# A graph network kernel on one core: small operands of VectorE's two-input passes placed in PSUM

**Profiler page.** How to read it: one execution, slowest core, us unless ns; L and a number is a source line. 1 busy time by engine, 2 the same in 40 slices (tenths; PEclk the granted TensorE clock), 3 DMA queues, 4 the chain that set the end, 5 groups by cost and what they waited for, 6 DMA issues and landing times.

```text
span 1455.1 us, 11938 instructions
## 1 busy us (share of the span) xinstructions
PE 544.0 (37%) x2429; PEld 403.1 (28%) x2429; DVE 808.2 (56%) x2053; ACT 309.3 (21%) x572; POOL 1093.3 (75%) x994
## 2 busy tenths in 40 slices
PE   0375555555454554121322112231212058544420
PEld 0143323333232333121222102221212057544420
DVE  4677555555555584665575655655654365444420
ACT  0142222222222222222222212222221122111100
POOL 5777777777777772887877875778878777777775
PEclk9997777777776776655566555655565555555555
DMA  1100000000000011111112111111100000000000
GB/s 25 46 14 19 13 19 19 19 19 19 19 19 18 19 31 34 64 55 57 63 42 70 63 42 49 43 57 57 46 14 30 31 7 11 11 11 11 11 11 9
DMA packets 43828, 44.16 MB, mean 30 GB/s; under 512 B 26257, under 2 KB 40458, under 8 KB 43786
## 3 DMA queue, kind: packets, MB, share of 16 engines
q1 hardware_dynamic: 12298, 32.89, 6.1%
q0 software_dynamic: 31488, 10.89, 4.4%
HBM read 26.52 MB, written 22.48 MB: 34 GB/s over the span
## 4 chain that ended last, share of the span: by engine, by line
POOL 66%; issue 21%; DMA 4%; DVE 3%; PE 3%; SPq 2%; ACT 0%; POOLq 0%; DVEq 0%; ACTq 0%
POOL y_ring L442 30%; POOL x_ring L442 24%; POOL out_dram L512 12%; DMA brow<-in_L_gnn_b_dram 2%; DMA y_ring<-y_by_slot,si_ring 1%; PE bank L712 1%; SPq L349 1%; PE bank L702 0%; PE bank L583 0%; DVE sc_in L1191 0%; DVE sc_out L1111 0%; SPq L334 0%; SPq L339 0%; SPq L340 0%; DMA y_by_slot<-j_y,j_i 0%
## 5 line engine op out<-in xcount | busy, mean ns | idle before, releaser
L442 POOL DMA_INDIRECT y_ring<-y_by_slot,si_ring x392 | 477.5, 1218 | 123.9 <-issue 122.7
L442 POOL DMA_INDIRECT x_ring<-in_x_dram,si_ring x196 | 210.7, 1075 | 59.7 <-issue 59.7
L442 POOL DMA_INDIRECT x_ring<-in_x_dram,di_ring x196 | 200.3, 1022 | 60.6 <-issue 60.3
L512 POOL DMA_INDIRECT out_dram<-o_ring,di_ring x196 | 199.4, 1018 | 61.1 <-issue 60.7
L1098 DVE TENSOR_SCALAR_CACHE_REDUCE hits<-bank,src 128x196 f32<-128x196 f32 x196 | 82.1, 419 | 168.5 <-PE bank L559 163.9
L666 PE MATMUL bank<-ident,x1d 128*128 128x128 f32 x196 | 43.9, 380 | 316.0 <-DVE x1d L1178 316.0
L666 PEld LDWEIGHTS bank<-ident,x1d 128*128 128x128 f32 x196 | 35.0, 201 | 319.2 <-issue 300.1
L712 PE MATMUL bank<-wf,ZT 128*128 128x32 f32 x392 | 87.9, 392 | 30.4 <-ACT ZT L935 30.4
L712 PEld LDWEIGHTS bank<-wf,ZT 128*128 128x128 f32 x392 | 88.1, 332 | 35.9 <-ACT ZT L935 35.9
L1189 DVE COPY si_ring<-slot_i 128x14 int32 (+1 forms) x24 | 4.3, 178 | 168.4 <-DMA y_ring<-y_by_slot,si_ring 168.4
L568 PE MATMUL bank<-ident,x_ring 128*128 128x128 f32 x98 | 26.9, 419 | 159.0 <-DMA x_ring<-in_x_dram,si_ring 154.1
(11 more groups left out here) (230 smaller groups left out, 1372.6 us busy)
## 6 DMA issues: line engine op xcount, KB each, us to landing
xin<-in_x_dram SPq DMA_DIRECT2D x13, 960.0 KB
out_dram<-od SPq DMA_DIRECT2D x13, 960.0 KB
y_by_slot<-T SPq DMA_DIRECT2D x28, 224.0 KB, 1.9
y_ring<-y_by_slot,si_ring POOLq DMA_INDIRECT x392, 2.3
x_ring<-in_x_dram,di_ring POOLq DMA_INDIRECT x196, 2.4
x_ring<-in_x_dram,si_ring POOLq DMA_INDIRECT x196, 2.4
out_dram<-o_ring,di_ring POOLq DMA_INDIRECT x196, 2.1
brow<-in_L_gnn_b_dram SPq DMA_DIRECT2D x1, 192.0 KB
```

The costliest lines, as they stand in the source:

```text
L442: nc.gpsimd.indirect_dma_start(out=ring, out_offset=None, in_=table, in_offset=bass.IndirectOffsetOnAxis(ap=idx[:, s, k:k + 1], axis=0), b ...
L512: nc.gpsimd.indirect_dma_start(out=out[:, :], out_offset=bass.IndirectOffsetOnAxis(ap=di_ring[:, s, k:k + 1], axis=0), in_=o_ring[:, s, k, ...
```

**Old kernel.**

- median of three runs: 1462.31 us
- the profiled execution's own span: 1455.1 us
- GpSimd (POOL) busy: 1093.3 us, 75% of the span
- VectorE (DVE) busy: 808.2 us, 56%
- TensorE (PE) busy: 544.0 us, 37%
- ScalarE (ACT) busy: 309.3 us, 21%
- chain that ended last: POOL 66%, issue 21%, DMA 4%, DVE 3%, PE 3%
- of it, the gathers into `y_ring`: 30%
- 700 to 1000 us: in each 100 us POOL is busy 72.0 to 80.5 us, DVE 57.2 to 59.8 us, PE 20.3 to 24.0 us
- 1200 to 1455 us (scatters): POOL 188.4 us, DVE 89.8 us

**Task.**

```python
# layer 0: an MLP on every edge, averaged at its target
msg = concat([x[dst], x[src] - x[dst]])
m = relu(relu(relu(msg @ W1 + b1) @ W2 + b2) @ W3 + b3) @ W4 + b4
x = layernorm(x + segment_sum(m, dst) / max(count, 1))

# layer 1: a Chebyshev filter with three terms
deg = segment_sum(edge_weight, dst)
dinv = where(deg > 0, rsqrt(deg), 0)
w_hat = -dinv[dst] * edge_weight * dinv[src]
prop = lambda v: segment_sum(w_hat[:, None] * v[src], dst)
Tx1 = prop(x)
Tx2 = 2 * prop(Tx1) - x
x = layernorm(x + relu(x @ W[0] + Tx1 @ W[1] + Tx2 @ W[2] + b))
```

**Change tried.** In the y stages the mask of the scan, the edge weights, the negated squared degree factors, and four of the row statistics are kept in PSUM banks 4, 5 and 7. Edge weights and degree factors are copied there once by VectorE. The statistics whose square root ScalarE takes stay in SBUF; the reciprocal reads them there and writes its result to PSUM. The transposes of the last stage use banks 1 and 3 in place of 4 and 5, with one more wait on TensorE ahead of that stage. The first and the last stage keep their operands in SBUF.

```diff
-        ZT_ps = [bank[4], bank[5]]
+        ZT_ps = [bank[1], bank[3]]
+        mk_ps = bank[4][:, 0:D * (C + 1)].rearrange("p (f t) -> p f t", t=C + 1)
+        w_ps = bank[5][:, 0:T]
+        nd2_ps = bank[5][:, T:2 * T]
+        st_ps = bank[7][:, 0:4 * R].rearrange("p (k r) -> p k r", r=R)
+        SUM1, RSTD1, SUM2, RSTD2 = range(4)
...
+            need(pe, v_dh, NK * 4 + 1)
             finish(0, 0)
...
-                nc.scalar.copy(mk[:, :, 1:C + 1],
+                m = mk_ps if stage else mk
+                nc.scalar.copy(m[:, :, 1:C + 1],
...
+                m = mk_ps if stage else mk
                 dve.tensor_tensor_scan(sc_out[:, :, :].rearrange("p f t -> p (f t)"),
+                                       m.rearrange("p f t -> p (f t)") if stage else
                                        mk[:, :, :].rearrange("p f t -> p (f t)"),
...
-            def norm_sum(at, rows, k, n, pn=P):
-                at.link(dve.tensor_reduce(st[0:pn, k, 0:n], rows, AX, ALU.add))
+            def norm_sum(at, rows, of, n, pn=P):
+                at.link(dve.tensor_reduce(of[0:pn, 0:n], rows, AX, ALU.add))
...
-            def invert(at, k, n, pn=P):
-                at.link(dve.reciprocal(st[0:pn, k, 0:n], st[0:pn, k, 0:n]))
+            def invert(at, o, of, n, pn=P):
+                at.link(dve.reciprocal(o[0:pn, 0:n], of[0:pn, 0:n]))
...
-                                  w_eff[:, bass.ds(c * C, C)].rearrange("p (o t) -> p o t", o=1)
+                                  w_ps[:, bass.ds(c * C, C)].rearrange("p (o t) -> p o t", o=1)
...
-                    dve.tensor_tensor(T1[:, cols, :], sums, over_f(ndinv2[:, cols], C), ALU.mult).then_inc(v_y2, 1)
+                    dve.tensor_tensor(T1[:, cols, :], sums, over_f(nd2_ps[:, cols], C), ALU.mult).then_inc(v_y2, 1)
...
-                norm_sum(at, xin[0:pn, 0:rn, :], 3, rn, pn)
-                centre(x1d[0:pn, 0:rn, :], xin[0:pn, 0:rn, :], 3, rn, pn).then_inc(v_dxc, 1)
+                norm_sum(at, xin[0:pn, 0:rn, :], sums_in, rn, pn)
+                centre(x1d[0:pn, 0:rn, :], xin[0:pn, 0:rn, :], sums_in, rn, pn).then_inc(v_dxc, 1)
...
-                invert(at, 4, rn, pn)
-                scaled(x1d[0:pn, 0:rn, :], x1d[0:pn, 0:rn, :], 4, rn, pn).then_inc(v_dx1, 1)
+                invert(at, st_ps[:, RSTD1, :], st[:, 4, :], rn, pn)
+                scaled(x1d[0:pn, 0:rn, :], x1d[0:pn, 0:rn, :], st_ps[:, RSTD1, :], rn, pn).then_inc(v_dx1, 1)
...
+            at.done(dve.tensor_copy(w_ps, w_eff[:, :]))
+            at.done(dve.tensor_copy(nd2_ps, ndinv2[:, :]))
+            dve.memset(mk_ps[:, :, 0:1], 0.0).then_inc(v_const, 1)
```

More of the change, by code:

```diff
@@ L736, in _, with deviation @@
             act.wait_ge(v_fill, 9)
-            def deviation(ss, n, pn=P):
-                return nc.scalar.activation(st[0:pn, ss, 0:n], st[0:pn, ss, 0:n], ACT.Sqrt, bias=epsc[0:pn, 0:1])
+            def deviation(of, n, pn=P):
+                return nc.scalar.activation(of[0:pn, 0:n], of[0:pn, 0:n], ACT.Sqrt, bias=epsc[0:pn, 0:1])
             def look(c, u, s):
@@ L858, in deviate_1 @@
                 need(act, v_dss, k + 1)
-                deviation(4, rn, pn).then_inc(a_dsd, 1)
+                deviation(st[:, 4, :], rn, pn).then_inc(a_dsd, 1)
             def move_x1T(w0, pn=P, banks=BANKS):
@@ L874, in deviate_2 @@
                 need(act, v_dss2, k + 1)
-                deviation(5, rn, pn).then_inc(a_dsd2, 1)
+                deviation(st[:, 5, :], rn, pn).then_inc(a_dsd2, 1)
             def both(i, k, stage):
@@ L926, in z_part @@
                 nc.scalar.copy(Z[s][:, :, 0:D], X1[:, bass.ds(c * C, C), :]).then_inc(a_z, 1)
-            act.wait_ge(v_const, 3)
+            act.wait_ge(v_const, 4)
             z_part(0, 0)
@@ L940, in finish @@
                 need(act, v_fss, c + 1)
-                deviation(7, C).then_inc(a_fsd, 1)
+                deviation(st[:, 7, :], C).then_inc(a_fsd, 1)
             for c in (2 * LOOPS - 2, 2 * LOOPS - 1):
@@ L1164, in _, with centre, norm_squares, scaled @@
             link(dve.tensor_tensor(j_i[:, :], tmp[:, 3:4], tmp[:, 2:3], ALU.add))
-            def norm_sum(at, rows, k, n, pn=P):
-                at.link(dve.tensor_reduce(st[0:pn, k, 0:n], rows, AX, ALU.add))
-            def centre(o, rows, k, n, pn=P):
-                return dve.scalar_tensor_tensor(out=o, in0=over_f(st[0:pn, k, 0:n], n), scalar=-1.0 / D, in1=rows,
+            def norm_sum(at, rows, of, n, pn=P):
+                at.link(dve.tensor_reduce(of[0:pn, 0:n], rows, AX, ALU.add))
+            def centre(o, rows, of, n, pn=P):
+                return dve.scalar_tensor_tensor(out=o, in0=over_f(of[0:pn, 0:n], n), scalar=-1.0 / D, in1=rows,
                                                 op0=ALU.mult, op1=ALU.add)
[L1173 to L1178, removed]
+            def norm_squares(sq, of, n, pn=P):
+                return dve.tensor_reduce(of[0:pn, 0:n], sq, AX, ALU.add)
+            def scaled(o, rows, of, n, pn=P):
+                return dve.scalar_tensor_tensor(out=o, in0=rows, scalar=RT32, in1=over_f(of[0:pn, 0:n], n),
                                                 op0=ALU.mult, op1=ALU.mult)
-            def invert(at, k, n, pn=P):
-                at.link(dve.reciprocal(st[0:pn, k, 0:n], st[0:pn, k, 0:n]))
+            def invert(at, o, of, n, pn=P):
+                at.link(dve.reciprocal(o[0:pn, 0:n], of[0:pn, 0:n]))
             def weigh(at, c, s, i, stage, ahead=True):
@@ L1197, in weigh, with dense_centre @@
                     cols = bass.ds(c * C, C)
-                    dve.tensor_tensor(T1[:, cols, :], sums, over_f(ndinv2[:, cols], C), ALU.mult).then_inc(v_y2, 1)
-            def dense_centre(at, k, pn=P, rn=R):
+                    dve.tensor_tensor(T1[:, cols, :], sums, over_f(nd2_ps[:, cols], C), ALU.mult).then_inc(v_y2, 1)
+            def dense_centre(at, k, pn=P, rn=R, sums_in=st_ps[:, SUM1, :]):
                 dve.wait_ge(s_xin, (k + 1) * 16)
-                norm_sum(at, xin[0:pn, 0:rn, :], 3, rn, pn)
-                centre(x1d[0:pn, 0:rn, :], xin[0:pn, 0:rn, :], 3, rn, pn).then_inc(v_dxc, 1)
+                norm_sum(at, xin[0:pn, 0:rn, :], sums_in, rn, pn)
+                centre(x1d[0:pn, 0:rn, :], xin[0:pn, 0:rn, :], sums_in, rn, pn).then_inc(v_dxc, 1)
             def dense_squares_1(k, pn=P, rn=R):
                 need(dve, a_dsq, k + 1)
-                norm_squares(sqd[0:pn, 0:rn, :], 4, rn, pn).then_inc(v_dss, 1)
+                norm_squares(sqd[0:pn, 0:rn, :], st[:, 4, :], rn, pn).then_inc(v_dss, 1)
             def dense_x1(at, k, pn=P, rn=R):
                 need(dve, a_dsd, k + 1)
-                invert(at, 4, rn, pn)
-                scaled(x1d[0:pn, 0:rn, :], x1d[0:pn, 0:rn, :], 4, rn, pn).then_inc(v_dx1, 1)
+                invert(at, st_ps[:, RSTD1, :], st[:, 4, :], rn, pn)
+                scaled(x1d[0:pn, 0:rn, :], x1d[0:pn, 0:rn, :], st_ps[:, RSTD1, :], rn, pn).then_inc(v_dx1, 1)
             def dense_sum(at, k, w0, pn=P, rn=R, banks=BANKS):
@@ L1226, in dense_sum @@
                 need(dve, v_dh, w0 + len(banks))
-                norm_sum(at, rd[0:pn, 0:rn, :], 2, rn, pn)
-                centre(rd[0:pn, 0:rn, :], rd[0:pn, 0:rn, :], 2, rn, pn).then_inc(v_dxc2, 1)
+                norm_sum(at, rd[0:pn, 0:rn, :], st_ps[:, SUM2, :], rn, pn)
+                centre(rd[0:pn, 0:rn, :], rd[0:pn, 0:rn, :], st_ps[:, SUM2, :], rn, pn).then_inc(v_dxc2, 1)
             def dense_squares_2(k, pn=P, rn=R):
                 need(dve, a_dsq2, k + 1)
-                norm_squares(od[0:pn, 0:rn, :], 5, rn, pn).then_inc(v_dss2, 1)
+                norm_squares(od[0:pn, 0:rn, :], st[:, 5, :], rn, pn).then_inc(v_dss2, 1)
             def dense_out(at, k, pn=P, rn=R):
                 need(dve, a_dsd2, k + 1)
-                invert(at, 5, rn, pn)
-                scaled(od[0:pn, 0:rn, :], rd[0:pn, 0:rn, :], 5, rn, pn).then_inc(v_od, 1)
+                invert(at, st_ps[:, RSTD2, :], st[:, 5, :], rn, pn)
+                scaled(od[0:pn, 0:rn, :], rd[0:pn, 0:rn, :], st_ps[:, RSTD2, :], rn, pn).then_inc(v_od, 1)
             def both(at, i, k, stage, more=True):
@@ L1306, in make_y1 @@
                 at.done(dve.tensor_scalar(rstd[:, cols], st[:, 6, 0:C], 1.0, None, ALU.mult))
-                at.link(scaled(X1[:, cols, :], X1[:, cols, :], 6, C))
+                at.link(scaled(X1[:, cols, :], X1[:, cols, :], st[:, 6, :], C))
                 dve.tensor_tensor(T1[:, cols, :], X1[:, cols, :], over_f(dinv[:, cols], C),
@@ L1368, in _ @@
                                      op0=ALU.mult, op1=ALU.add).then_inc(v_slot, 1)
-            dense_centre(at, 0)
+            dense_centre(at, 0, sums_in=st[:, 3, :])
             make_y1(LAST - 1, at)
@@ L1481, in finish @@
                 need(dve, v_fh, c + 1)
-                norm_sum(at, cr, 6, C)
-                centre(cr, cr, 6, C).then_inc(v_fxc, 1)
+                norm_sum(at, cr, st[:, 6, :], C)
+                centre(cr, cr, st[:, 6, :], C).then_inc(v_fxc, 1)
```

(6 more changed lines are left out.)

**Outcome.** Run time went down by 6.0%.

The changed kernel takes 1373.52 us (median of four runs, 1371.78 to 1374.31) against 1461.56 us before: a ratio of 0.9401, interval 0.9383 to 0.9419, or 88 us less. The two profiled executions differ by 1455.1 - 1372.4 = 82.7 us; the one of before was the fastest of its runs.

What follows compares the result with a forecast made beforehand. The prediction took GpSimd's queue of 392 gathers to bound the y stages. Releasing 87 us of held time, less 5 us for the last chunks and scatter waits, gave 1380 us, 8 in 10 between 1371 and 1398.

Steps and rivals of the forecast that it cites:

- GpSimd's queue bounds the y stages and VectorE's own time does not matter: In the two y stages GpSimd issues 392 gathers serially, waiting only for its own issue, about 0.3 us each.
- shorter VectorE passes alone would bring nothing: In the y stages VectorE is busy for some 60% of the gathers, so shortening its passes alone was put at no gain.
- held time is 392 x 0.22 = 87 us: Y-stage gathers averaged 1218 ns against 0.99 us free; over 392 gathers, 87 us was claimed as held time.
- a PSUM operand frees the gather: Passes reading one input from PSUM do not hold gathers: one at 663.89 us took 0.99 us, against 2.60 when held.
- the strongest doubt: Rival: the pass's form, broadcast operands included, causes the hold; nothing is released, about 1466 us; slower was given 0.03.
- PSUM operands cost VectorE nothing: On VectorE, 448 elements took 624 ns with a PSUM bank and 625 without, so no visible cost.
- the gathers, faster, still bound a pair of chunks: After the change a pair of chunks needs 36 us of GpSimd against an estimated 31 us for VectorE's chain.
- 5 us would come back where the scatters begin: The last two chunks run beside final-stage passes with SBUF operands, and waits may return at the scatters: 5 us taken off.

**Why the prediction was right.**

The main cause of the 88 us is shown by one pair of runs: with every extra tile and instruction of the change, but the operands in SBUF, the kernel took 1461.71 us, as before; with them in PSUM 1373.52 us. The gathers into the y ring averaged 1226 ns in the first and 1002 ns in the second. GpSimd paces the y stages, and a gather that starts inside a VectorE pass (one instruction) with two SBUF inputs is held until that pass ends; one input in PSUM removes the hold.

Point by point:

- **That GpSimd's queue bounds the y stages and VectorE's own time does not matter: right.** VectorE's busy time went from 808.2 to 809.6 us while the span fell by 82.7. Its idle time ahead of new chunks fell from 168.4 to 92.8 us.
- **That shorter VectorE passes alone would bring nothing: not so.** This step left out that a pass also sets how long a gather is held. With each dense pass cut into two halves, all operands in SBUF and VectorE's work slightly longer, the kernel took 1405.47 us against 1459.97 before.
- **That held time is 392 x 0.22 = 87 us: right.** The gathers lost 84.8 us of busy time, from a mean of 1218 to 1002 ns. The product was worked loosely: 392 x 0.22 is 86.2, and the two lengths that it started from, 1218 and 990 ns, give 89.4 us.
- **That a PSUM operand frees the gather, read from a single gather inside a pass over a matmul's bank: right**. The trace of before has 21 gathers that started in such a pass, and the longest took 1.00 us. It holds also where the PSUM operand is a broadcast of 60 values, the second input, or the mask of a scan. That was the strongest doubt, that the form of the pass holds and not the place of its operand. The same change with its operands in SBUF answers it, since the forms are the same there and the gain is gone.
- **That PSUM operands cost VectorE nothing: right.** The dense passes took 2154 to 2157 ns against 2157 to 2158, the scan 1156 against 1162.
- **That the gathers, faster, still bound a pair of chunks: right.** Between them stands only their own issue, 123.3 of 123.9 us; their waits for VectorE came to 0.6 us. The margin has become small: in the pair from 611 us VectorE waited 5.21 us for one chunk and 0.65 us for the other, out of 36.5, so its own chain takes 30.6 us, where the prediction put 31.
- **That 5 us would come back where the scatters begin: wrong in size.** From the start of the last gather to the end the kernel took 272.6 us after the change and 272.1 before, so 0.5 us came back. The scatters waited 0.6 us for VectorE, 0.3 before, and the last gathers lost about 0.9 us to passes of the last stage with two SBUF inputs, 1.2 before. Without that term the sum would have been 1462.3 - 87 = 1375 us against 1373.52 measured; with it the forecast was 1380, and the measured time lies near the lower end of the range of 1371 to 1398.

How the gain divides: with the row statistics alone in PSUM the kernel took 1385.19 us, with mask, weights and degree factors alone 1445.12 us. So the four passes of 2.16 us in each dense tile carry most of it, and the short passes of about 1 us little. A hold lasts from the gather's start to the end of the pass, so with a gather every 1.30 us a long pass costs far more per us than a short one: in the trace of before a dense pass held gathers for 1.46 us on average, a weighting of 0.92 us for 0.23 and a scan of 1.16 us for 0.19. The dense passes cut in two, all in SBUF, showed this without any PSUM, as told above.

The Trainium skill ("SBUF — State Buffer", section "SBUF: two separate sides", under "Who interferes with whom") says that a VectorE instruction with two SBUF inputs contends with a GpSimd instruction that reads SBUF, and one with at most one SBUF input, outside the two-port modes, does not. Both halves agree with the runs: a gather took 1226 ns on average with all operands of the passes in SBUF and 1002 ns with one in PSUM.

**What to carry to other kernels.**

Where GpSimd's indirect DMAs set the pace, compare their lengths one by one in the timeline: a few lengths well above the common one, each ending the same time after a VectorE pass, are holds, and the mean less the common length, times the count, is what there is to win. Put the small input of the long two-input passes (a row statistic, a mask, a weight) in a free part of PSUM, the longest passes first; where PSUM is full, cutting such a pass in two is worth a try (here 54.5 of 88 us). Check that VectorE still has idle time in the stage, since GpSimd's faster pace uses it up.

**What the runs showed of the hardware.**

- **The hold acts on a gather's start.** Held gathers ended 0.86 to 0.94 us after a dense pass and 0.80 to 0.83 us after a weighting or a scan, and a free one took 0.99, so I estimate that the hold falls in the first 0.05 to 0.2 us of a gather and the rest of it runs free. A pass that begins after a gather's start does not hold it: in the kernel before, 34 dense passes began 0.06 to 1.00 us into a gather that nothing held; each ran at its usual 2.16 us, and the gathers took 0.99 to 1.01 us. These rows of its timeline show one, and then a gather that starts inside that pass:

```profile
647.37 1.00 POOL L442 DMA_INDIRECT y_ring<-y_by_slot,si_ring  x1 [0.30 <-issue]
...
648.02 2.16 DVE L1178 SCALAR_TENSOR_TENSOR x1d<-x1d,st 128x1920 f32<-128x1920 f32 x1
648.67 2.37 POOL L442 DMA_INDIRECT y_ring<-y_by_slot,si_ring  x1 [0.30 <-issue]
```

  The same section of the Trainium skill says that whichever of the two starts first gets the port pair for its whole instruction. For the gather as GpSimd's instruction these rows show otherwise: the pass started at 648.02, 0.65 us into a gather that ran to 648.37, and was no longer for it.

- **A short copy on VectorE ends with the gather that it meets.** The copy of 32 values ahead of the scan averaged 188 ns before and 231 ns after, up to 0.41 us. The timeline of the kernel after, around one of them:

```profile
1064.85 0.90 DVE L1200 TENSOR_TENSOR sc_in<-y_ring,bank 128x448 f32<-128x448 f32 x1
1065.09 1.00 POOL L447 DMA_INDIRECT y_ring<-y_by_slot,si_ring  x1 [0.30 <-issue]
1065.68 0.41 DVE L1114 COPY sc_in<-sc_out 128x32 f32<-128x32 f32 x1
```

  Gather and copy both end at 1066.09. The whole trace has the same pattern: ten of the 28 copies began 0.21 to 0.41 us before the end of a gather, and all ten ended within 0.01 us of it, 0.20 to 0.41 us long. The other 18 took at most 0.19 us, one that began 0.48 us before a gather's end among them, and in the kernel before no copy began in that stretch. So by these times a gather holds a copy, over its last 0.4 us or so and not over its whole length; no run took the gathers away from the copies to test it. It adds 1.2 us of VectorE time in 28 copies, off the path.
